# Heads' results turned on VectorE in blocks of 32, and the final combination by VectorE alone

**Trace summary.** How to read it: one execution, slowest core, us unless ns; L and a number is a source line. 1 busy time by engine, 2 the same in 40 slices (tenths; PEclk the granted TensorE clock), 3 DMA queues, 4 the chain that set the end, 5 groups by cost and what they waited for, 6 DMA issues and landing times.

```text
span 396.8 us, 7239 instructions
## 1 busy us (share of the span) xinstructions
PE 328.5 (83%) x2337; PEld 222.9 (56%) x2337; DVE 252.7 (64%) x573; ACT 214.7 (54%) x370; POOL 208.8 (53%) x231
## 2 busy tenths in 40 slices
PE   3789788888988988979687759999989999999800
PEld 2546455555655655646354436565578878888400
DVE  2288878987977878877979653363224434444397
ACT  2428687776876866865856584310145545554100
POOL 3345734755474473653534478477515546666371
PEclk9899999999999999999999795999999999999965
DMA  7225641545336316308331102139354544542394
GB/s 215 72 92 194 205 162 40 177 159 165 88 124 206 99 44 214 108 14 306 108 107 39 69 34 81 43 120 319 109 143 147 161 128 144 154 141 65 102 375 159
DMA packets 37315, 53.89 MB, mean 136 GB/s; under 512 B 7450, under 2 KB 30109, under 8 KB 35232
## 3 DMA queue, kind: packets, MB, share of 16 engines
q1 hardware_dynamic: 33488, 44.77, 34.3%
q0 software_dynamic: 3792, 8.66, 6.4%
HBM read 40.16 MB, written 15.21 MB: 140 GB/s over the span
## 4 chain that ended last, share of the span: by engine, by line
PE 55%; DVE 16%; ACT 10%; issue 8%; POOL 7%; DMA 2%; SPq 1%; DVEq 0%; POOLq 0%; ACTq 0%
PE ps L1196 15%; PE ps L697 10%; PE ps L1227 7%; PE ps L1322 6%; PE ps L714 5%; POOL sorted_rows L506 5%; DVE neg_max L951 5%; ACT z L1096 4%; PE ps L1349 4%; ACT z L1105 4%; PE ps L688 3%; PE ps L1190 2%; DVE w_gu L617 2%; DVE z L940 2%; DVE x L586 2%
## 5 line engine op out<-in xcount | busy, mean ns | idle before, releaser
L951 DVE TENSOR_REDUCE neg_max<-ps 128x4 f32<-128x1024 f32 x64 | 77.9, 1220 | 32.6 <-PE ps L1349 21.8
L1096 ACT ACTIVATE z<-ps 128x1024 f32<-128x1024 f32 x64 | 65.4, 1022 | 51.2 <-PE ps L1322 44.7
L878 POOL TENSOR_TENSOR z<-z,all_max 128x1024 f32<-128x1024 f32 x24 | 56.5, 2354 | 59.7 <-ACT z L1096 59.7
L1105 ACT ACTIVATE z<-z 128x1024 f32<-128x1024 f32 x64 | 67.2, 1050 | 3.9 <-POOL z L878 3.5
L557 POOL DMA_INDIRECT y_dram<-xn,ids x47 | 46.2, 984 | 41.6 <-issue 27.5
L1322 PE MATMUL ps<-q_t,k_head 32*128 32x256 f32 x448 | 63.4, 400 | 5.6 <-ACT z L1096 3.8
L1349 PE MATMUL ps<-k_head,q_t 32*128 32x512 f32 x224 | 63.1, 640 | 0.0
L940 DVE TENSOR_TENSOR z<-z,all_max 128x1024 f32<-128x1024 f32 x40 | 53.0, 1324 | 5.7 <-ACT z L1096 5.7
L1322 PEld LDWEIGHTS ps<-q_t,k_head 32*128 32x128 f32 x448 | 38.5, 184 | 24.9 <-issue 14.6
L697 PE MATMUL ps<-w_gu,xn_t 128*128 x188 | 48.4, 380 | 0.0
L1227 PE MATMUL ps<-z,v_one 128*32 128x256 f32 x512 | 37.6, 415 | 11.5 <-ACT z L1105 7.4
(11 more groups left out here) (133 smaller groups left out, 553.0 us busy)
## 6 DMA issues: line engine op xcount, KB each, us to landing
all_max<-max_dram SPq DMA_DIRECT2D x16, 1024.0 KB, 4.9
ctx_t<-sorted_rows SPq DMA_DIRECT2D x47, 136.0 KB, 2.3
w_gu<-y_dram SPq DMA_DIRECT2D x8, 512.0 KB, 7.3
sorted_rows<-clear_tile SPq DMA_DIRECT2D x17, 136.0 KB, 2.1
x<-in_x SPq DMA_DIRECT2D x8, 256.0 KB, 5.1
ctx_t<-in_ctx_t SPq DMA_DIRECT2D x8, 256.0 KB, 5.4
w_gu<-in_gate SPq DMA_DIRECT2D x4, 512.0 KB, 6.2
w_gu<-in_up SPq DMA_DIRECT2D x4, 512.0 KB, 7.6
```

The source lines that it names most:

```text
L878: nc.gpsimd.tensor_tensor(z[:, u % 2, kt, :], z[:, u % 2, kt, :], all_max[:, u // 2, u % 2, :], ALU.add).then_inc(less_max_done[1], 1)
L951: nc.vector.tensor_reduce(neg_max[:, g, 8 * hp:8 * hp + 8].rearrange("p (j t) -> p j t", t=ST)[:, :, t], src.rearrange("p r (m k) -> p (r ...
L1096: nc.scalar.activation(z[:, u % 2, kt, :], ps_slot[SLOT_AT["t", b, i] % SCORE_SLOTS].rearrange("p r n -> p (r n)"), ACT.Abs).then_inc(abs_ ...
L1105: nc.scalar.activation(z[:, u % 2, kt, :], z[:, u % 2, kt, :], ACT.Exp, scale=SCALE).then_inc(probs_done, 1)
```

**Starting point.**

| | before |
|---|---|
| median of 3 runs | 399.61 us |
| profiled execution's own time | 398.65 us |
| its span | 396.8 us |
| PE busy | 328.5 us (83%) |
| DVE busy | 252.7 us (64%) |
| ACT busy | 214.7 us (54%) |
| POOL busy | 208.8 us (53%) |

**Task.**

```python
x = x + attention(layernorm(x), ctx)          # per batch and head:
    scores = abs(fft(Q) @ fft(K).T) / sqrt(16)
    out = softmax(scores) @ V
    return out @ Wo.T + bo
x = x + moe(layernorm(x))                     # per token:
    out = sum over 2 chosen experts of weight * (silu(t @ gate) * (t @ up)) @ down
    out = out + (silu(t @ sh_gate.T) * (t @ sh_up.T)) @ sh_down.T
```

**Patch.** DVE's copies of o0 to o3 out of PSUM become transposes of 32x32 blocks. One reciprocal, one multiplication and one more transpose by DVE then yield o_t for the whole batch; f_slots0, f_slots1 and f_heads leave PLAN and CHAIN, with their twelve transposes by PE and a copy by ACT. The order of the rows of Wo and bv is changed on the host to fit. The second part: POOL combines nothing any more and DVE all 16 tiles; g0 and g1 of shared block 3 leave CHAIN and the loop of visits for the end, and d0 and d1 of that block are added behind the first combining step of tile 3.

```diff
-COMBINE_POOL = (3, 7, 11)
-COMBINE_DVE = tuple(t for t in range(NT) if t not in COMBINE_POOL)
...
-    [("p_q0", 2), ("f_slots0", -1), ("f_slots1", -1)],
+    [("p_q0", 2)],
     [("o0", 0), ("p_q1", 2)],
-    [("f_heads", -1), ("f_h", -2), ("p_v0", 1)],
+    [("f_h", -2), ("p_v0", 1)],
...
-CHAIN = [("o3", 7), ("f_h", 6), ("f_slots0", 7), ("f_slots1", 7), ("g0", 0), ("f_heads", 7), ("f_router", 6), ("f_out0", 7), ("f_out1", 7),
+CHAIN = [("o3", 7), ("f_h", 6), ("g0", 0), ("f_router", 6), ("f_out0", 7), ("f_out1", 7),
          ("g1", 0), ("g2", 0), ("f_h", 7), ("g3", 0), ("f_router", 7), ("g0", 1), ("d0", 0), ("rank", 1), ("d1", 0), ("g1", 1), ("g2", 1),
-         ("g3", 1), ("g0", 2), ("d0", 1), ("d1", 1), ("visits", 0), ("g1", 2), ("g2", 2), ("g3", 2), ("g0", 3), ("d0", 2), ("d1", 2)]
+         ("g3", 1), ("g0", 2), ("d0", 1), ("d1", 1), ("visits", 0), ("g1", 2), ("g2", 2), ("g3", 2), ("d0", 2), ("d1", 2)]
 NORMALISE_BEHIND = ("g1", 0)
 
-LOOP_UNITS = {20: [("g1", 3)]}
-LAST_UNITS = [("g2", 3), ("g3", 3), ("d0", 3), ("d1", 3)]
-DVE_USES = ("rank", "visits", "g2", "g3", "d0", "d1", "f_slots0", "f_slots1", "f_out0", "f_out1", "f_router", "bias", "p_v0", "p_v1", "o0", "o1", "o2", "o3")
+LOOP_UNITS = {}
+LAST_UNITS = [("g0", 3), ("g1", 3), ("g2", 3), ("g3", 3), ("d0", 3), ("d1", 3)]
+
+DOWN_BEHIND = 3
...
-        o_slots = sb("o_slots", [P, NU, S])
-        inv_sum = sb("inv_sum", [P, ST, H])
-        o_norm = sb("o_norm", [P, ST, D])
+
+
+        o_blocks = sb("o_blocks", [P, KT, S // 32, NU // KT, SLOT])
+        inv_sum = sb("inv_sum", [P, KT * (S // 32) * (NU // KT)])
+        o_norm = sb("o_norm", [P, KT * (S // 32) * (NU // KT), HD])
...
-            pool_combine(pool)
...
                 misc_read_of(name, at)
+                if (name, at) == ("o3", B - 1):
+                    normalise_heads(B - 1)
...
-            for name, at in LAST_UNITS:
+            for name, at in LAST_UNITS[:4]:
                 misc_read_of(name, at)
             weights()
-            for t in COMBINE_DVE:
+            for t in range(NT):
                 dve.wait_ge(y_in_done[t // (NT // CHUNKS)], 16)
                 nc.vector.scalar_tensor_tensor(y_in[:, 0, t, :], y_in[:, 0, t, :], weight[:, 0, t:t + 1], x1[:, t, :],
                                                ALU.mult, ALU.add).then_inc(part_done, 1)
-                if t != COMBINE_DVE[0]:
-                    combine(COMBINE_DVE.index(t) - 1)
-            combine(len(COMBINE_DVE) - 1)
-
-        def pool_combine(pool):
-
-            links = 0
-            pool.wait_ge(weight_done, 1)
-            for t in COMBINE_POOL:
-                pool.wait_ge(y_in_done[t // (NT // CHUNKS)], 16)
-                for k in range(TOPK):
-                    last = nc.gpsimd.tensor_tensor(y_in[:, k, t, :], y_in[:, k, t, :], weight[:, k, t:t + 1].to_broadcast([P, D]),
-                                                   ALU.mult)
-                last.then_inc(combine_link, 1)
-                links += 1
-                pool.wait_ge(combine_link, links)
-                nc.gpsimd.tensor_tensor(y_in[:, 0, t, :], y_in[:, 0, t, :], x1[:, t, :], ALU.add).then_inc(combine_link, 1)
-                links += 1
-                pool.wait_ge(combine_link, links)
-                nc.gpsimd.tensor_tensor(x1[:, t, :], y_in[:, 1, t, :], y_in[:, 0, t, :], ALU.add).then_inc(out_done_pool, 1)
+                if t > 0:
+                    combine(t - 1)
+                if t == DOWN_BEHIND:
+                    for name, at in LAST_UNITS[4:]:
+                        misc_read_of(name, at)
+            combine(NT - 1)
...
-            def normalise_heads(b, t):
-
-                m, n = shared(f"f_slots{t}", b)
-                heads = ps_misc[m].rearrange("p (h n) -> p h n", h=H)
-                dve.wait_ge(misc_full[m], n + 1)
-                if t == 0 and b > 0:
-                    made(dve, "f_heads", b - 1)
-                nc.vector.reciprocal(inv_sum[:, t, :], heads[:, :, HD]).then_inc(inv_sum_done, 1)
-                dve.wait_ge(inv_sum_done, b * ST + t + 1)
-                nc.vector.tensor_tensor(o_norm[:, t, :].rearrange("p (h n) -> p h n", h=H), heads[:, :, 0:HD],
-                                        inv_sum[:, t, :].unsqueeze(2).to_broadcast([P, H, HD]), ALU.mult).then_inc(misc_read[m], 1)
+            def normalise_heads(b):
+
+                for u in range(NU):
+                    read(dve, f"o{u}", b)
+                heads = o_blocks[:, :, :, :, :].rearrange("p c q a n -> p (c q a) n")
+                nc.vector.reciprocal(inv_sum[:, :], heads[:, :, HD]).then_inc(inv_sum_done, 1)
+                dve.wait_ge(inv_sum_done, b + 1)
+                nc.vector.tensor_tensor(o_norm[:, :, :], heads[:, :, 0:HD], inv_sum[:, :].unsqueeze(2).to_broadcast([P, NU * S // 32, HD]),
+                                        ALU.mult).then_inc(o_norm_done, 1)
+                dve.wait_ge(o_norm_done, b + 1)
+                if b > 0:
+                    made(dve, "f_out1", b - 1)
+                nc.vector.transpose(o_t[:, :, :].rearrange("p c s -> p (c s)"), o_norm[:, :, :].rearrange("p a n -> p (a n)")).then_inc(o_t_done, 1)
...
-                    nc.vector.tensor_copy(o_slots[:, int(name[-1]), :], src[:, 0:S]).then_inc(misc_read[m], 1)
+                    u = int(name[-1])
+                    nc.vector.transpose(o_blocks[:, u // 2, :, u % 2, :], src[:, 0:S].rearrange("p (q n) -> p q n", n=SLOT)).then_inc(misc_read[m], 1)
...
+                    if i == 2 and b > 0:
+                        normalise_heads(b - 1)
...
-                elif name == "f_heads":
-                    nc.scalar.activation(o_t[:, :, :].rearrange("p k s -> p (k s)"), src, ACT.Copy).then_inc(misc_read[m], 1)
...
-                elif name in ("f_slots0", "f_slots1"):
-                    t = int(name[-1])
-                    if t == 0:
-                        for u in range(NU):
-                            read(pe, f"o{u}", b)
-                    last = transposes(dst, [o_slots[:, u, t * P:t * P + P] for u in range(NU)])
-                elif name == "f_heads":
-                    for t in range(ST):
-                        read(pe, f"f_slots{t}", b)
-                    last = transposes(dst, [o_norm[:, t, k * P:k * P + P] for k in range(KT) for t in range(ST)])
                 elif name in ("f_out0", "f_out1"):
                     t = int(name[-1])
-                    read(pe, "f_heads", b)
+                    pe.wait_ge(o_t_done, b + 1)
...
+    o_order = np.arange(D).reshape(KT, 2, 4, HD).transpose(0, 2, 1, 3).reshape(D)
```

More of the change, by code:

```diff
@@ L63 @@
 ]
-CHAIN = [("o3", 7), ("f_h", 6), ("f_slots0", 7), ("f_slots1", 7), ("g0", 0), ("f_heads", 7), ("f_router", 6), ("f_out0", 7), ("f_out1", 7),
+CHAIN = [("o3", 7), ("f_h", 6), ("g0", 0), ("f_router", 6), ("f_out0", 7), ("f_out1", 7),
          ("g1", 0), ("g2", 0), ("f_h", 7), ("g3", 0), ("f_router", 7), ("g0", 1), ("d0", 0), ("rank", 1), ("d1", 0), ("g1", 1), ("g2", 1),
-         ("g3", 1), ("g0", 2), ("d0", 1), ("d1", 1), ("visits", 0), ("g1", 2), ("g2", 2), ("g3", 2), ("g0", 3), ("d0", 2), ("d1", 2)]
+         ("g3", 1), ("g0", 2), ("d0", 1), ("d1", 1), ("visits", 0), ("g1", 2), ("g2", 2), ("g3", 2), ("d0", 2), ("d1", 2)]
 NORMALISE_BEHIND = ("g1", 0)
-LOOP_UNITS = {20: [("g1", 3)]}
-LAST_UNITS = [("g2", 3), ("g3", 3), ("d0", 3), ("d1", 3)]
-DVE_USES = ("rank", "visits", "g2", "g3", "d0", "d1", "f_slots0", "f_slots1", "f_out0", "f_out1", "f_router", "bias", "p_v0", "p_v1", "o0", "o1", "o2", "o3")
+LOOP_UNITS = {}
+LAST_UNITS = [("g0", 3), ("g1", 3), ("g2", 3), ("g3", 3), ("d0", 3), ("d1", 3)]
+DOWN_BEHIND = 3
+DVE_USES = ("rank", "visits", "g2", "g3", "d0", "d1", "f_out0", "f_out1", "f_router", "bias", "p_v0", "p_v1", "o0", "o1", "o2", "o3")
 LESS_MAX_POOL = (1, 3, 5)
@@ L309, in program @@
         inv_sum_done = sem("inv_sum_done")
+        o_norm_done = sem("o_norm_done")
+        o_t_done = sem("o_t_done")
         bo_added = sem("bo_added")
@@ L354, in program @@
         out_done = sem("out_done")
-        combine_link = sem("combine_link")
-        out_done_pool = sem("out_done_pool")
         weight_done = sem("weight_done")
@@ L495, in sp_experts @@
                 done = (c + 1) * NT // CHUNKS
-                sp.wait_ge(out_done, sum(t < done for t in COMBINE_DVE))
-                if any(t in COMBINE_POOL for t in range(done - NT // CHUNKS, done)):
-                    sp.wait_ge(out_done_pool, sum(t < done for t in COMBINE_POOL))
+                sp.wait_ge(out_done, done)
                 sp.dma_start(out_rows[:, c], x1[:, at, :]).then_inc(stored, 16)
@@ L558, in pool_experts, with dve_experts @@
                                              y_rows[v % RING], None, bounds_check=PAIRS - 1, oob_is_err=False).then_inc(y_out[v % RING], 16)
-            pool_combine(pool)
-        def dve_experts(dve, route, misc_read_of):
+        def dve_experts(dve, route, misc_read_of, normalise_heads):
```

(15 more changed lines are left out.)

**After the run.** Change in run time: -2.9%.

The kernel after takes 388.06 us, the median of 4 runs (385.97 to 391.27), against 399.96 us of before (now 4 runs, 399.02 to 401.43): a ratio of 0.9705, 95% interval 0.9633 to 0.9777, so about 12 us faster. The profiled execution took 385.97 us, its span is 384.1 us. PE is busy 321.9 us (before 328.5), DVE 254.6 (252.7), ACT 211.8 (214.7), POOL 200.7 (208.8).

The account below looks back on a forecast made before the run. TensorE was taken to set the batches' pace, with DVE binding nearly together after the change. Savings of 14.7 us in seven passes, 1.2 behind the last batch and 4.1 at the end sum to 20 us: 380 us, range 372 to 389.

Parts of the forecast that it names:

- PE sets the pace of a batch: Batch stages: PE busy 24.57 of 27.99 us; twelve transposes (1.8) and waits for o_t (1.3), q_t (0.8) go, together 3.9.
- DVE's work rises to about 23.7 us: Batches: four copies become four transposes, one of 512 columns is new; PE and DVE bind nearly together, period 25.9 us.
- The small normalisations become one of about the same sum: DVE's work per batch: the two small normalisations of heads merge into one, costing about the same sum.
- Two full in-order engines do not mesh: Batches: PE and DVE, both nearly full, do not mesh perfectly, so a period of 25.9 us was taken, 2.1 less.
- Seven passes of 2.1 us make 14.7 us: Batches: seven passes hold a part with the shortened period, each 2.1 us less, 14.7 us in all.
- 1.2 us behind the last batch: Behind the last batch: heads reach Wo earlier, but f_h, g0 and the router stand in front; 1.2 us saved.
- 4.1 us at the end: End: DVE combines without POOL, steps start about 2.9 us earlier, end near 390.3 us; 4.1 us saved.
- The strongest way to the other side: Batches: if transposes cost 4.7 ns a column, DVE gains 6 us a batch, period 29, kernel 404 us.

**Why the prediction was right in direction and range, and where it missed.**

The kernel was forecast at 380 us (372 to 389) and took 388.06, near the upper end. The main cause of the outcome: twelve transposes per batch and two round trips between engines left TensorE's path (about 8 us), and the end became 4 us shorter by a new order of the last shared block and by DVE combining without POOL beside it. 8 us more were expected, 6.8 of them in the batches by the traces. There DVE's longer block of work in slots 2 and 3 holds back the reading of o0, four heads' results, out of a PSUM bank that PE needs next. PE idles 2.2 us for it in the fourth to sixth batch, and in three of the seven batches its clock falls to half for a while, which costs about 1.6 us each time. With POOL's masking of the keys alone moved away from this block the kernel took 380.55 us.

- **PE sets the pace of a batch, and loses about 1.8 us of work and 2.1 us of waits for two results of ACT, o_t and q_t.** Right in kind: PE's work per batch fell from 24.57 to 22.85 us, and both waits are gone. Their size was misread. The 6.4 us of the window's row for o_t are four waits of 1.59 us, not five of 1.3, and the 5.0 for q_t are five of 1.0; that makes 2.6 us a full batch. And they did not leave PE that much less idle: the new wait of 2.2 us took their place, so idle time fell from 3.42 to 2.97 us a batch.
- **DVE's work rises to about 23.7 us, so that both engines bind nearly together and the period becomes 25.9.** The period is right where the clock held: 23.5 us of DVE's work and 25.82 us for a batch (by the forecast's own terms, 0.7 and 4 times 0.04 added to 23.0, DVE would come to 23.9). It was not set by two engines full of work, as PE still idled 2.97 us in it and DVE 2.3. The transposes were sized well (433 and 712 ns, forecast 450 and 700).
- **The small normalisations become one of about the same sum.** Too low: two reciprocals and multiplications took 1.35 us before, one of each takes 1.4 to 1.5 after. The multiplication alone takes 0.69 us, but 1.15 where POOL's masking of the keys runs beside it.
- **Two full in-order engines do not mesh.** Right as a guess, without a mechanism. The runs give it: PE waits for a bank that DVE reads out only behind everything that stands ahead of it in DVE's order, and a change of that block's length goes into PE's wait one for one. 1.0 us less of block (masking of the keys moved) took 1.0 from the wait, 0.7 us less (largest logits moved) took 0.7, and 0.25 us more (normalisation one slot later) added 0.26. The length of that batch, at full clock in all four kernels, changed by 0.8, 0.2 and 0.3 us, as other waits shift too. When the masking of the keys was moved in the kernel before, its time stayed where it was (400.49 against 400.60 us), so this dependence came with the change.
- **Seven passes of 2.1 us make 14.7 us.** This is the step that failed: the batches gave 7.9. The term was oversized in two ways. First, not seven passes hold such a part: the first gained nothing (20.39 against 20.41 us), the second and the last 1.1 and 1.2, the third and fourth 2.3 and 2.2. Second, TensorE's clock fell to half in three passes. The fifth and sixth gained 0.6 each, at 27.4 us in place of 25.8, as it fell behind the idle stretch: 3.2 us for the two. The seventh has a fall as well; with the largest logits moved out of DVE's block it had none and took 22.5 us in place of 24.0. The forecast knew no cost of a wait beyond its own length. The sum was not out of reach: with the masking moved the seven batches took 167.6 us, 15.3 less than before.
- **1.2 us behind the last batch.** 1.6 by the trace. The forecast gave no sum for it, so that it comes near is luck.
- **4.1 us at the end.** 4.2 by the trace; the second part alone, on the kernel before, brought 3.8 us (396.00 against 399.79). The start of the combining, 2.7 us earlier for 2.9, and the steps of DVE without POOL, 14.0 us for 14.2, came as worked out.
- **The strongest way to the other side, a transpose of 4.7 ns a column.** Did not happen: about 1.1 ns a column. Its 404 us don't follow from its own terms either: a period of 29 us is 7 us more in seven passes, and with 4.1 us less at the end that is some 402.5.

Stated before the runs and wrong, too: that moving DVE's reciprocal, multiplication and second transpose from slot 2 to slot 4 would free the batches (376 to 381 us forecast). It took 391.63, as PE then waited 1.8 to 2.1 us for DVE's copy of v_one, another bank that it needs, and its clock fell at that wait in four batches.

What stays open is why an idle stretch of 2.2 us is followed by a fallen clock in one batch and not in the batch before, and how many batches of the other executions had it, as only one is traced. Their granted clocks fit such falls: 0.949 and 0.948 on the mean of the executions of 385.97 and 386.36 us, 0.930 and 0.939 of those of 389.76 and 391.27.

**What to carry to other kernels.**

When work moves from a busy engine to one that is 82% busy in the same period (23.00 of 27.99 us), don't add up the period alone. List what stands in the receiving engine's order ahead of each buffer that the first engine waits for: here 0.7 us per batch taken out of that list, the search for the largest logits, which has nothing to do with heads, were worth 5.6 us in all, most of it by the clock that no longer fell. And ask what runs on POOL at that place before choosing the place: the same multiplication took 0.69 us alone, 1.15 beside POOL's masking and 1.62 on the mean beside POOL's subtraction.

**What the runs showed of the hardware.**

- A multiplication on DVE with both inputs in SBUF (128x512, float32) took 692 ns with POOL quiet, 1150 beside POOL's masking and 1310 to 2160 (mean 1619) beside POOL's subtraction; POOL's two maskings took 2.05 us in a place where DVE's two-input work did not meet them, 3.0 where it did. In all six batches where they met, the multiplication ended 0.54 or 0.55 us behind POOL's subtraction however early it had begun, so it was waiting its turn, and POOL's subtraction, which had begun first, kept its 2.35 us. Where DVE had begun first, POOL's subtraction took 2.79. The Trainium skill ("SBUF — State Buffer", Who interferes with whom) says that a DVE instruction with two SBUF inputs contends with a GpSimd instruction that reads SBUF, and here the traces agree. DVE's transpose from SBUF to SBUF, with one input, took 711 to 714 ns in all five kernels that have it, also beside POOL's subtraction.
- TensorE's granted clock fell to half (1.2 GHz) behind idle stretches of about 2.2 us in some batches of the changed kernel, at 1.6 us for each fall, and at stretches of 1.8 to 2.1 us in the kernel whose normalisation stands two slots later. In the two kernels whose waits were 1.2 and 1.5 us it stayed at 1.00 in the four full batches, and in the kernel before, with waits of 1.6 us, too; that is where most of the 5.6 us came from that 0.7 us less of block per batch brought. The length of one stretch does not settle it: in the seventh batch it fell at a wait of 1.18 us in the changed kernel and in the one with the masking moved, and did not behind the same wait in the one with the logits moved.
- POOL's help at the end cost DVE more than it saved: DVE's 26 steps with POOL's three tiles took 15.4 us, 32 steps and two adds by DVE alone 14.0.
